# Constant matmuls into an unread PSUM bank while TensorE waits, at the start, at two norms and at one passage

## What was changed

A tile `warm` of 128x128 bf16 is set to 1.0 by VectorE at the start. `keep_warm(bank, times)` multiplies it with itself, read four times over (512 columns), into a bank whose content nobody reads then. The calls stand before waits of TensorE: 14 before the first weights are there; 14 and 4 after the transposes of batch 0 and of batch 1 at the first norm; 18 once the first gathered rows are in, and then 10 and 4, at the second norm; 12 between the projections of batches 0 and 1 at the end of the third stage; and 10 after the transposes of batch 0 in the fourth. Nothing else is changed.

```diff
--- before.py
+++ after.py
@@ -92,6 +92,7 @@
         ident = sb("ident", [P, P])
         identb = sb("identb", [P, P], BF16)
         maskb = sb("maskb", [P, P], BF16)
+        warm = sb("warm", [P, P], BF16)
         bn = sb("bn", [P, TT, 6])
         mv = sb("mv", [P, TT, 2])
         sd = sb("sd", [P, TT])
@@ -370,7 +371,10 @@
             pool_c(pool)
 
         def pe_b(pe):
-            pe_transpose_tokens(pe, X, "x_ready", lambda t: t + 1)
+            pe_transpose_tokens(pe, X, "x_ready", lambda t: t + 1, batches=(0,))
+            keep_warm(4, 14)
+            pe_transpose_tokens(pe, X, "x_ready", lambda t: t + 1, batches=(1,))
+            keep_warm(4, 4)
             pe.wait_ge(sem("route_in"), 32)
             pe.wait_ge(sem("xT_ready"), 4)
             for t in range(TT):
@@ -648,7 +652,12 @@
         VG_BANK = [0, 1, 2, 3, 6, 7, 4, 5]
 
         def pe_c(pe):
-            pe_transpose_tokens(pe, X, "x_ready", lambda t: TT + t + 1)
+            pe.wait_ge(sem("yr_in0"), 16 * QT)
+            keep_warm(5, 18)
+            pe_transpose_tokens(pe, X, "x_ready", lambda t: TT + t + 1, batches=(0,))
+            keep_warm(5, 10)
+            pe_transpose_tokens(pe, X, "x_ready", lambda t: TT + t + 1, batches=(1,))
+            keep_warm(5, 4)
             pe.wait_ge(sem("c_in"), C_LOADS)
             pe.wait_ge(sem("xT_ready"), 6)
             for c in range(B):
@@ -764,6 +773,8 @@
 
             pe.wait_ge(sem("c_copied"), TT)
             for t in range(TT):
+                if t == QT:
+                    keep_warm(2, 12)
                 if t % QT == 0:
                     pe_transpose_tokens(pe, R, "c_gated", lambda t: 1 + t // QT, batches=(t // QT,))
                     pe.wait_ge(sem("xT_ready"), 7 + t // QT)
@@ -1134,6 +1145,7 @@
                 ins.then_inc(sem("d_wo"), 1)
 
             turn_tokens(0, 0)
+            keep_warm(2, 10)
             for at in range(4):
                 piece(*PIECES[at])
             turn_tokens(1, 6)
@@ -1735,6 +1747,12 @@
             pool_b(pool)
 
 
+        def keep_warm(bank, times):
+
+            for _ in range(times):
+                nc.tensor.matmul(PS[:, bank, :], warm[:, :], warm[:, :].unsqueeze(1).to_broadcast([P, 4, P]), start=True,
+                                 stop=True)
+
         def pe_transpose_tokens(pe, src, ready, ready_at, batches=range(B), bank=0):
 
 
@@ -1748,6 +1766,8 @@
 
         @block.tensor
         def _(pe):
+            pe.wait_ge(sem("warm_set"), 1)
+            keep_warm(7, 14)
             pe.wait_ge(sem("w_qk0"), 32)
             for n in range(8):
                 c, w, j = n // 4, n // 2 % 2, n % 2
@@ -1932,6 +1952,7 @@
         @block.vector
         def _(dve):
             own = Chain(dve, sem("dve_own"))
+            nc.vector.memset(warm[:, :], 1.0).then_inc(sem("warm_set"), 1)
 
             def to_q32(n):
                 c, w, j = n // 4, n // 2 % 2, n % 2
```

## The computation

```python
x = L0_attn_x                                   # (2, 512, 256)
x = _layernorm(x + L0_attn(x))                  # A: 16 heads of 16, ALiBi bias, causal softmax, output projection
x = _layernorm(x + L0_ffn(x))                   # B: shared expert + top-1 of 8 experts (router, silu(g) * u, down)
x = _layernorm(x + L1_attn(x))                  # C: gated linear attention, 16 heads, per-head norm, silu gate, Wo
x = _layernorm(x + L1_ffn(x))                   # D: rmsnorm, causal attention with 16 heads of 128, wo, residual,
                                                #    then E: rmsnorm, shared expert + top-6 of 16 experts
```

## Baseline

| | |
|---|---|
| time, median of 3 (lowest to highest) | 1125.62 us (1125.31 to 1127.38) |
| profiled execution: time, span | 1125.8 us, 1124.0 us |
| mean granted TensorE clock | 0.933 of full speed |
| TensorE matmul busy | 975.1 us, 87% |
| VectorE busy | 640.7 us, 57% |
| ScalarE busy | 402.9 us, 36% |
| GpSimd busy | 291.6 us, 26% |

### Its profile

One profiled execution on the slowest core, in us unless ns is written; L12 is line 12 of the kernel. 1 busy time (PEld: TensorE's weight loads), 2 busy tenths in 40 slices (PEclk: granted clock), 3 DMA queues, 4 the chain that ended last, 5 costly groups with the idle time before them and its releaser, 6 DMA issues. The chain is left out here.

```text
span 1124.0 us, 15565 instructions
## 1 busy us (share of the span) xinstructions
PE 975.1 (87%) x5415; PEld 715.6 (64%) x5416; DVE 640.7 (57%) x1378; ACT 402.9 (36%) x850; POOL 291.6 (26%) x352
## 2 busy tenths in 40 slices
PE   7066987999992889868999999999999879999995
PEld 3023445666661345456888888888888668888884
DVE  5264764322224345777777777787777655444445
ACT  3003453222120432224555555545555332222222
POOL 1000000200005054532443434334340305343420
PEclk9657999799996799989999999999999899999998
DMA  9993009401113200001112111211101105434321
GB/s 258 116 153 86 4 4 370 172 24 35 41 37 119 75 1 1 28 2 38 38 40 75 39 39 38 70 44 39 38 11 38 57 3 154 128 99 131 100 71 37
DMA packets 44473, 80.05 MB, mean 71 GB/s; under 512 B 5280, under 2 KB 30096, under 8 KB 44400
## 3 DMA queue, kind: packets, MB, share of 16 engines
q1 hardware_dynamic: 40544, 73.03, 23.5%
q0 software_dynamic: 1264, 4.06, 1.0%
q10 hardware_dynamic: 2592, 2.00, 0.7%
HBM read 69.74 MB, written 9.34 MB: 70 GB/s over the span
## 5 line engine op out<-in xcount | busy, mean ns | idle before, releaser
L1552 POOL CAST WP_high<-A 128x256 fp32r<-128x256 f32 x128 | 52.9, 413 | 240.2 <-DVE rinv L1338 233.8
L1238 ACT ACTIVATE A<-PS,negmax 128x128 f32<-128x128 f32 (+3 forms) x128 | 67.7, 529 | 129.5 <-DVE negmax L1332 129.5
L1554 POOL TENSOR_TENSOR WP_low<-A,WP_high 128x256 fp32r<-128x256 f32 x128 | 98.8, 772 | 10.2
L1977 DVE TENSOR_REDUCE negmax<-PS 128x1 f32<-128x128 f32 (+3 forms) x128 | 59.0, 486 | 60.3 <-PE PS L1778 60.1
L1443 ACT ACTIVATE A<-PS 128x512 f32<-128x512 f32 x50 | 29.8, 598 | 143.3 <-PE PS L1483 143.3
L1483 PE MATMUL PS<-XT_high,W_high 128*128 128x512 f32 x200 | 79.1, 395 | 0.0
L1625 DVE TENSOR_TENSOR A<-PS,A 128x512 f32<-128x512 f32 x44 | 30.4, 692 | 85.2 <-PE PS L1483 80.8
L1483 PE MATMUL PS<-XT_low,W_high 128*128 128x512 f32 x200 | 78.6, 393 | 0.0
L1483 PE MATMUL PS<-XT_high,W_low 128*128 128x512 f32 x200 | 78.5, 393 | 0.0
L1341 DVE TENSOR_SCALAR A<-A,rinv 128x128 f32<-128x128 f32 (+3 forms) x128 | 74.8, 585 | 4.5
L1776 PE MATMUL PS<-A 128*128 128x128 bf16 (+3 forms) x128 | 42.5, 349 | 35.3 <-DMA A<-qk_parts 27.3
(11 more groups left out here) (279 smaller groups left out, 2604.7 us busy)
## 6 DMA issues: line engine op xcount, KB each, us to landing
A<-in_w_qkv SPq DMA_DIRECT2D x16, 768.0 KB, 4.4
A<-in_w_chunks SPq DMA_DIRECT2D x25, 384.0 KB, 3.3
A<-in_L_w_gate_up SPq DMA_DIRECT2D x8, 1024.0 KB, 13.3
A<-qk_parts SPq DMA_DIRECT2D x24, 256.0 KB, 14.8
A<-in_L_w_down SPq DMA_DIRECT2D x8, 512.0 KB, 12.2
A<-in_w_o SPq DMA_DIRECT2D x16, 256.0 KB, 2.6
A<-cw_rows SPq DMA_DIRECT2D x8, 512.0 KB, 4.0
qk_parts<-A SPq DMA_DIRECT2D x8, 384.0 KB, 10.9
```

The lines of the kernel that those rows point to most:

```text
L1238: nc.scalar.activation(PB1[:, N % 4, 0:w], PS[:, N % 2, 0:w], ACT.Exp, bias=negmax[:, N % 8:N % 8 + 1], accum_out=rowsum[:, N % 8:N % 8 + ...
L1554: nc.gpsimd.tensor_tensor(WP[m % 2][1][:, half], raw, WP[m % 2][0][:, half].bitcast(F32), ALU.subtract)\
L1977: nc.vector.tensor_reduce(negmax0[:, b, bass.ds(QT * h + i, 1)], PS[:, 6 + i % 2, 0:(i + 1) * P], AX_X, ALU.max, negate=True).then_inc(sem ...
```

## Expected

The prediction took TensorE to bound the kernel where the change acts, its clock falling during waits. Savings of 5.5 + 2.5 + 3 + 0.5 = 11.5 us gave 1114.1 us; it predicted 1114.5 us, from 1109.5 to 1121.

## Timing with the edit

Faster: a run takes 0.79% less time than it did.

| | before | after |
|---|---|---|
| median of 5 (lowest to highest) | 1125.62 us (1123.85 to 1127.38) | 1116.1 us (1113.86 to 1121.79) |
| ratio after / before | | 0.9921, 95% interval 0.9902 to 0.9939 |
| profiled execution: time, span | 1125.8 us, 1124.0 us | 1113.86 us, 1112.1 us |
| mean granted TensorE clock | 0.933 | 0.951 |

The kernel is 0.79% faster, 8.9 us by the ratio (6.9 to 11.0). The profiled execution of after is the fastest of its five; the two profiled spans differ by 11.9 us. After the change the executions lie 7.9 us apart, before it 3.5 us. Of those after, the two slowest (1118.81 and 1121.79 us) had a mean granted clock of 0.945, the three others (1113.86 to 1116.1 us) one of 0.948 to 0.951.

A forecast was written before the change was run, and what follows sets the result against it.

The forecast's parts named there:

- First norm: Waits at the first norm: router 3.4 us less, experts 2.2, transposes 0.3 at full clock; 5.5 us reach the end.
- Second norm: Gate matmuls at the second norm 2.5 us less, transposes 0.5; counted 2.5 us, as the clock may fall after the 18.
- Passage: Third to fourth stage: projection of batch 1 1.9 us, transposes 0.5, first pieces 1.5; counted 3 us after VectorE's part.
- Start: Constant matmuls before the first weights at the kernel's start: 0.5 us counted, without further detail.
- No cost: Constant matmuls in TensorE's waits cost nothing if they fit: 14 at 0.24 us are 3.4 us in 3.8.
- The slower outcome: At the waits the clock falls anyway, constant matmuls at 0.43 us each overrun, giving 1132.7 us; chance of slower 0.04.

## Looking back

### Why the forecast time held, and which terms were mis-sized

The forecast was 1114.5 us (1109.5 to 1121), faster; measured are 1116.1 us and a ratio of 0.9921 (0.9902 to 0.9939). The main cause is the granted clock of TensorE: constant matmuls of 512 columns, put into its waits, let much of the work behind the waits run at 2.4 GHz instead of 1.2 GHz. With the same 86 matmuls cut to 8 columns each, the ratio was 1.0004 (0.9987 to 1.0021) and the 32 router matmuls took 6.97 us as before; with 512 columns they took 3.71 us.

The forecast added 5.5, 2.5, 3 and 0.5 us for the four places, 11.5 us; the profiled pair shows 4.4, 3.3, 1.6 and 1.0 us there, 10.3 us, and the ratio says 8.9 us. Two terms were too large and two too small, so a part of the closeness is luck.

- **First norm, forecast 5.5 us.** The trace shows 4.4 us. The parts of the forecast were 3.4 us for the router, 2.2 for the experts and 0.3 for the transposes, which add up to 5.9 and not to the 5.5 that it carried. The router gave 3.3 us and the transposes 0.6. The step that the expert matmuls would wholly run at full clock failed: the clock fell to 0.5 at about 200.5 us, while TensorE was at work, and was back at about 203.9 us, so the first eight took 5.38 us (before the change 5.99) and gave 0.6 us. They took 5.38 us in two other kernels with these constant matmuls as well (without the 18 at the second norm, and with the groups doubled). Only with the constant matmuls of this norm alone did they take 3.68 us, and the place gave 6.1 us. The stage behind it passed everything on: from the matmuls that follow the first eight expert matmuls to the second norm all but one of the profiled kernels take 152.0 to 152.3 us. With doubled groups it is 153.2 us, by the overrun before the norm.
- **Second norm, forecast 2.5 us.** The trace shows 3.3 us. The forecast counted less than the rows gave, in case the 18 matmuls behind the first gathered rows end too early and the clock falls again. They ended 4.1 us too early and the clock did fall, so the transposes of batch 0 took 1.87 us (at full clock those of batch 1 took 1.41), but the 10 behind them brought the clock back. Without the 18 the kernel had a ratio of 0.9925 (0.9902 to 0.9948), the same within the intervals.
- **Passage, forecast 3 us.** The trace shows 1.6 us up to the first scores. The forecast counted 1.9 us for the projection of batch 1, 0.5 for its transposes and 1.5 for the first pieces, less 0.9 for VectorE's chain. The step that failed is that a faster projection starts the pieces sooner. The first piece waits for VectorE's split of the tokens of batch 0, and that comes 11.8 us after the transposes of gated batch 1 began, with the projection in 3.72 us and, with the constant matmuls of the passage alone, in 5.41 us. Before the change it came after 12.63 us; the 0.85 us between them match the transposes, which took 1.09 us instead of 1.93. The pieces did gain the 1.5 us (4.38 us before and 2.85 after, from the first piece to the first matmul of 256 columns). But the transposes and the wait ahead of the first scores took 1.63 us instead of 0.79, so 0.8 us of that was lost again. A further 1.5 us lie between the first scores and the end, where the profiled executions scatter from 611.8 to 616.4 us; how much of that belongs to the passage stays open.
- **Start, forecast 0.5 us.** The first projections ran faster, 14.00 us for 32 matmuls instead of 16.05, and VectorE finished its splits of them 1.9 us sooner. In the profiled pair 1.0 us of it is left at the first norm. But this stretch varies from 188.5 to 191.5 us between kernels, and the shortest has no constant matmul at the start, so what the start is worth is not shown, and no run had its 14 matmuls alone.
- **No cost.** The forecast that the groups fit their waits holds: at the first norm 14 matmuls took 3.19 us in a wait of 3.8 us, and the 0.78 us left show that nothing was delayed. Behind the other groups at the norms and the passage 0.2 to 4.1 us of waiting were left. The slower outcome (matmuls at 0.43 us each that overrun every wait, 1132.7 us) didn't come. Even with the groups doubled the kernel was faster than before, at a ratio of 0.9940 (0.9923 to 0.9956).

The terms together say 10.3 us and the profiled pair 11.9 us, but that execution was the fastest of five, and the ratio says 8.9 us. Timed alone, the first norm gives 0.24% (0.08 to 0.40), the second 0.10% (-0.01 to 0.20) and the passage 0.18% (0.06 to 0.30), 0.52% in sum against 0.79% (0.61 to 0.98) for the whole change, which has the start as well. That difference is within what these intervals allow, so the timings don't say whether the places add up. The traces say it for two of them: the second norm and the passage each gave the same alone as in the full change (3.3 and 1.6 us). For the two norms the timings say less than the traces: 2.7 us against 6.1, and 1.1 us against 3.3; for the passage it is 2.0 us against 1.6. An execution can lose elsewhere what a place gives: with the constant matmuls of the passage alone, a wait of 2.9 us in the third stage was followed by half clock until 11.6 us after it instead of 4.4 us, and the stage took 4.5 us longer. The mean granted clock of the executions points the same way: after the change the two slowest of five (1118.81 and 1121.79 us) had 0.945, the others 0.948 to 0.951. That this makes up the whole gap between traces and timings, and the wider spread after the change (1113.86 to 1121.79 us), wasn't shown.

The Trainium skill, "TensorE: Matmul & The Clock Gate", section "What's actually happening", says that what decides on the clock runs freely and is not reset when a kernel starts, so that the point at which the clock changes varies by about 500 ns. The traces agree that it varies, but by more than that: after the same wait of 2.9 us, with TensorE busy from then on, the clock came back 4.4 us later in one execution and 11.6 us later in another.

### What to carry to other kernels

Look for waits of TensorE behind which the PEclk column is at 0.5, and count only the work that runs there before the clock is back: half its time is the most that can be won. Constant matmuls of 512 columns helped where they directly precede the work, as 14 in a wait of 3.8 us do; with 8 columns they gave nothing, and neither did 18 that a further wait of 4.1 us follows. Keep a group shorter than its wait: doubled groups overran theirs and cost 3.8 us at their places in the profiled execution. Ask what the work behind the place starts: a projection that ran in 3.72 us instead of 5.62 gave nothing where VectorE's chain set the next start. Subtract what another engine's chain takes back behind the place, and judge by repeated timings, since the places where the clock falls move between executions.

### What the runs showed of the hardware

The PEclk column can't be trusted at the start of a trace. Windows of before, and its timeline of weight loads:

```profile
8.00:10.00 2.00, 2.00 (x3) 0.67 (x2) 0.00 (x0) 0.00 (x0) 0.00 (x0) 1.00 1.05 190
```

```profile
9.28 0.34 PEld L1757 LDWEIGHTS PS<-XT,A 128*128 128x128 f32 x1 [0.52 <-issue]
...
10.99 0.34 PEld L1757 LDWEIGHTS PS<-XT,A 128*128 128x128 f32 x1 [0.52 <-issue]
11.72 0.19 PEld L1757 LDWEIGHTS PS<-XT,A 128*128 128x128 f32 x1 [0.39 <-issue]
12.15 0.19 PEld L1757 LDWEIGHTS PS<-XT,A 128*128 128x128 f32 x1 [0.24 <-issue]
```

The column says 1.00, but up to about 11.7 us the pairs of weight load and matmul come every 0.85 us and the load takes 0.34 us; then they come every 0.43 us with 0.19 us. TensorE starts at half clock here. After the 14 constant matmuls, the same pairs come every 0.43 us from 8.11 us on. The Trainium skill, "TensorE: Matmul & The Clock Gate", section "Seeing it yourself", warns that the recorded clock events can be unreliable; this case's trace agrees, by the 0.85 us pairs under a clock of 1.00.

How long it took for the clock to come back under the same unbroken constant matmuls also varied: 2.9 us after their first at the second norm in the profiled execution of the change (347.74 to about 350.7 us), 2.9 us with those of the second norm alone (352.55 to about 355.4 us), and 6.0 us with the groups doubled (352.61 to about 358.6 us).
